# The second layer's attention with queries and keys turned in 32 by 32 blocks by VectorE

## The diff under test

It concerns the second layer's attention alone. VectorE turns queries and keys of a tile in 32 by 32 blocks in one instruction, from `raws` into the slots `QUERIES` and `OWN` of `turned`. In block q of 32 partitions there are then the channels of each head for the 32 positions of that quarter of the tile. Four transfers bring each quarter the keys of the other quarter of its sequence (`BEHIND` or `AHEAD`). The 64 score products of a tile (16 heads, 4 quarters) each take 18 rows and 32 weight columns of one row group, write the same 32 partitions of PSUM, and stream 64 columns; a product of one streamed column stands ahead of them. The PE transposes and ScalarE's two copies of queries and keys go. The order of the work in a step is changed on VectorE, ScalarE, GpSimd and TensorE.

```diff
+        raws = [room.over("qk").put("raw0", [P, 2, NH, HS]), qks0]
+        QUERIES, BEHIND, OWN, AHEAD = range(4)
+        turned = room.over("qks1").put("turned", [P, 4, NH, HS])
+        rests = [slice(q * HS, (q + 1) * HS) for q in range(P // HS)]
...
                                          dram[f"gate{l}0"][ds(SEQS * t + b, 1), :].broadcast_to([L, C])).then_inc(gate_in[v], 16)
+                    t = i - 1
+                    if not normed and within(t, T):
+                        sp.wait_ge(s["turn"], t + 1)
+                        for q in range(P // HS):
+                            sp.dma_start(turned[rests[q], BEHIND if q % 2 else AHEAD, :, :], turned[rests[q ^ 1], OWN, :, :]).then_inc(swapped, 16)
...
+                    pool.memset((qks if normed else raws)[u][:, :, :, HD:HS], 0.0).then_inc(s["init"], 1)
...
                         if within(i - 5, T):
                             add(i - 5, (u - 5) % TURN)
-                            factors(pool, res, s, i - 5)
+                        if within(i - 6, T):
+                            factors(pool, res, s, i - 6)
...
+                def blocks_turned(t, v):
+
+                    dve.wait_ge(s["qks"], t + 1)
+                    if isinstance(t, int) and t == 0:
+                        dve.wait_ge(s["init"], 2 + 2 * TURN)
+                    wait(dve, s["score"], 4 * t)
+                    dve.transpose(turned[:, :, :, :].rearrange("p (s n) h r -> p s n h r", n=2)[:, :, 0], raws[v][:, :, :, :]).then_inc(s["turn"], 1)
...
                     else:
-                        if within(i - 6, T):
-                            update(i - 6, (u - 6) % TURN)
-                            statistics(dve, res, s, bn, mv, idle_dve, 3, i - 6)
                         if within(i, T):
                             scaled_x(i)
...
+                        if within(i - 1, T):
+                            blocks_turned(i - 1, (u - 1) % 2)
+                        if within(i - 2, T):
+                            largest(i - 2)
+                        if within(i - 5, T):
+                            update(i - 5, (u - 5) % TURN)
                         if within(i - 4, T):
                             averaged(i - 4)
                         if within(i - 2, T):
-                            largest(i - 2)
                             subtract(i - 2)
+                        if within(i - 5, T):
+                            statistics(dve, res, s, bn, mv, idle_dve, 3, i - 5)
...
-                    wait(act, s["qTt"], t - 1)
-                    wait(act, s["kTt"], t - 1)
-                    act.activation(qks[v][:, :, :, 0:HD], heads(qp[:, :, 0:C]), ACT.Copy).then_inc(s["qks"], 1)
+                    wait(act, s["turn"], t - 1)
+                    act.activation(raws[v][:, :, :, 0:HD], heads(qp[:, :, 0:C]), ACT.Copy).then_inc(s["qks"], 1)
...
                     else:
-                        if within(i - 4, T):
-                            probabilities_out(i - 4, 1)
-                            probabilities_out(i - 4, 0)
-                        if within(i - 2, T):
-                            queries_out(i - 2)
-                        if within(i - 3, T):
-                            exp(i - 3)
-                        if within(i - 2, T):
-                            keys_out(i - 2)
                         if within(i, T):
                             normalise_x(i, u % 2)
                         elif ahead(i):
                             act.wait_ge(s["xT"], T)
                             act.wait_ge(s["rs"], 2 * GROUP)
                             norm(i - T - 1, (i - T - 1) % 2)
-                        if within(i - 5, T):
-                            split_o(i - 5)
+                        if within(i - 6, T):
+                            split_o(i - 6)
+                        if within(i - 4, T):
+                            exp(i - 4)
+                        if within(i - 2, T):
+                            slots(i - 2, u % 2)
                         if within(i - 1, T):
-                            slots(i - 1, (u - 1) % 2)
-                            values(i - 1, (u - 1) % TURN)
-                        if within(i, T):
-                            split_x(i)
-                        elif ahead(i):
-                            split(0, 0, i - T - 1)
+                            split_x(i - 1)
+                        elif ahead(i - 1):
+                            split(0, 0, i - T - 2)
+                        if within(i - 2, T):
+                            values(i - 2, (u - 2) % TURN)
+                        if within(i - 4, T):
+                            probabilities_out(i - 4, 0)
+                            probabilities_out(i - 4, 1)
                     if isinstance(i, int):
...
                     scores(1, s["score"])
+
+                def scores_by_block(t):
+
+                    pe.wait_ge(swapped, 16 * P // HS * (t + 1))
+                    if isinstance(t, int) and t == 0:
+                        pe.wait_ge(left["fed"], GROUP)
+                    wait(pe, s["sub"], t)
+                    pe.matmul(sp_[0:L, 1, 511:512], turned[0:HD, QUERIES, 0:2, :], turned[0:HD, OWN, 0, 0:1], start=True, stop=True)
+                    for h in range(NH):
+                        e, c = h % 4 // 2, (2 * (h // 4) + h % 2) * L
+                        for q in range(P // HS):
+                            r = slice(q * HS, q * HS + HD)
+                            keys = slice(BEHIND, BEHIND + 2) if q % 2 else slice(OWN, OWN + 2)
+                            mm = pe.matmul(sp_[rests[q], e, c:c + L], turned[r, QUERIES, h, :], turned[r, keys, h, :], start=True, stop=True)
+                            if h == NH - 1:
+                                mm.then_inc(s["score"], 1)
...
                         if within(i, T):
-                            vacated(i, ("kTe", 1, 2), ("prT1e", 1, 4), ("xs", 1, 1))
+                            vacated(i, ("prT1e", 1, 4), ("xs", 1, 1))
                             x_up(i, u % 2)
                         elif ahead(i):
-                            vacated(i, ("kTe", 1, 2), ("prT1e", 1, 4), ("xs", 1, 1))
+                            vacated(i, ("prT1e", 1, 4), ("xs", 1, 1))
                             crossed(i, 0)
                             group_up(i - T - 1)
+                        if within(i - 5, T):
+                            vacated(i, ("prT2e", 1, 4), ("olo", 1, 6))
+                            output_up(i - 5)
+                        if within(i - 1, T):
+                            qkv(i - 1, (u - 1) % 2, 1)
                         if within(i - 2, T):
-                            scores_even(i - 2)
+                            scores_by_block(i - 2)
                         if within(i - 4, T):
                             weighted(i - 4, u)
-                        if within(i - 2, T):
-                            scores_odd(i - 2)
                         if within(i - 3, T):
-                            vacated(i, ("olo", 1, 5), ("qTe", 1, 2), ("prT2e", 1, 4))
-                            probabilities_up(i - 3, 1)
-                            vacated(i, ("xs", 1, 0), ("kTe", 1, 2), ("prT1e", 1, 4))
+                            vacated(i, ("xs", 1, 0), ("prT1e", 1, 4))
                             crossed(i, 1)
                             probabilities_up(i - 3, 0)
+                            vacated(i, ("olo", 1, 5), ("prT2e", 1, 4))
+                            probabilities_up(i - 3, 1)
                         if within(i - 5, T):
                             project(i - 5)
-                        if within(i - 1, T):
-                            vacated(i, ("prT2e", 1, 3), ("olo", 1, 5), ("qTe", 1, 2))
-                            queries_up(i - 1, (u - 1) % 2)
-                            vacated(i, ("prT1e", 1, 3), ("xs", 1, 0), ("kTe", 1, 2))
-                            crossed(i, 1)
-                            keys_up(i - 1, (u - 1) % 2)
-                        if within(i, T):
-                            qkv(i, u % 2, 1)
-                        if within(i - 4, T):
-                            vacated(i, ("qTe", 1, 1), ("prT2e", 1, 3), ("olo", 1, 5))
-                            output_up(i - 4)
                         if within(i, T):
                             qkv(i, u % 2, 0)
```

More of the change, by code:

```diff
@@ L637, in one_layer @@
             "qTt", "kTt", "qTe", "kTe", "scoreA", "score", "mx", "sub", "exp", "prT1", "prT2", "prT1e", "prT2e", "pv", "rc", "o",
-            "oT", "ohi", "olo", "proj", "upd", "x", "bn", "ve", "rs", "nw")}
+            "oT", "ohi", "olo", "proj", "upd", "x", "bn", "ve", "rs", "nw", "turn")}
+        swapped = k.sem("swapped")
         rows_in = [k.sem(f"rows_in{u}") for u in range(2)]
@@ L755, in f_emit @@
                                      res["x"][:, ds(GROUP * (i - 2), GROUP), :]).then_inc(f["out"], 16)
-                sp.wait_ge(s["qTt"], T)
-                sp.wait_ge(s["kTt"], T)
+                if normed:
```

(6 more changed lines are left out.)

## The computation

```python
ada = silu(c) @ W_ada + b_ada        # one row for each sequence
shift_msa, scale_msa, gate_msa, shift_mlp, scale_mlp, gate_mlp = split(ada, 6)
h = layernorm(x) * (1 + scale_msa) + shift_msa
q, k, v = split(h @ W_qkv + b_qkv)   # 16 heads of 18 channels; the first layer also normalises q and k by head
attn = softmax(einsum('blhd,bmhd->bhlm', q * 18 ** -0.5, k))
x = x + gate_msa * (einsum('bhlm,bmhd->blhd', attn, v) @ W_proj + b_proj)
h = layernorm(x) * (1 + scale_mlp) + shift_mlp
x = x + gate_mlp * (gelu(h @ W_fc1 + b_fc1) @ W_fc2 + b_fc2)
```

## Where the time went without the edit

| what | before |
|---|---|
| time, median of 3 runs | 2204.69 us (2204.25 to 2206.34) |
| profiled execution, its own time | 2206.11 us |
| profiled execution, span | 2204.0 us |
| granted TensorE clock, mean | 0.983 |
| PE busy (TensorE matmul) | 2130.1 us, 97% |
| DVE busy (VectorE) | 1639.1 us, 74% |
| ACT busy (ScalarE) | 1358.6 us, 62% |
| POOL busy (GpSimd) | 968.3 us, 44% |
| chain that ended last: PE | 46% of the span |
| DMA issues: `l_gate`, 72.0 KB each, x256, issue to landing | 2.6 us median |
| DMA: packets; moved | 63515; 74.08 MB, mean 34 GB/s |

### One profiled run, no edit

The page is one execution under the profiler, slowest core; times in us unless marked ns, Lnnn a source line. Parts: engine busy times, 40 slices in busy tenths (PEclk is TensorE's granted clock), DMA queues, the critical chain, the costliest instruction groups (busy, mean ns, idle before and its releaser), DMA issues. The chain is left out here.

```text
span 2204.0 us, 68068 instructions
## 1 busy us (share of the span) xinstructions
PE 2130.1 (97%) x23773; PEld 1934.8 (88%) x23773; DVE 1639.1 (74%) x3594; ACT 1358.6 (62%) x3125; POOL 968.3 (44%) x1984
## 2 busy tenths in 40 slices
PE   5799999999999999999989999999998999999998
PEld 4689999999979888888878999999997899999997
DVE  7898888888877777777767776777776666666664
ACT  5798888888853333333358888888886433433331
POOL 4777777777733444444342333333333223233331
PEclk8899999999999999999999999999998999999999
DMA  8300000000010000000120000000000110111111
GB/s 274 104 20 22 18 20 19 18 21 18 22 26 23 22 11 21 21 21 12 45 65 13 21 16 19 16 17 18 16 19 21 33 44 27 38 43 43 43 42 34
DMA packets 63515, 74.08 MB, mean 34 GB/s; under 512 B 7136, under 2 KB 60264, under 8 KB 63412
## 3 DMA queue, kind: packets, MB, share of 16 engines
q1 hardware_dynamic: 62540, 71.22, 11.7%
q10 hardware_dynamic: 872, 1.48, 0.2%
HBM read 61.76 MB, written 10.91 MB: 33 GB/s over the span
## 5 line engine op out<-in xcount | busy, mean ns | idle before, releaser
L1305 ACT ACTIVATE l_hid<-qp,b 128x512 f32<-128x512 f32 x192 | 131.6, 685 | 382.7 <-PE qp L1508 382.7
L1060 DVE CAST l_h_hi<-l_hid 128x512 fp32r<-128x512 f32 x288 | 142.0, 493 | 250.7 <-ACT l_hid L1305 249.3
L210 POOL TENSOR_TENSOR rs<-ve,small 128x1 f32 (+1 forms) x192 | 139.9, 729 | 282.6 <-DVE ve L203 271.5
L1062 DVE TENSOR_TENSOR l_h_lo<-l_hid,l_h_hi 128x512 fp32r<-128x512 f32 x288 | 228.4, 793 | 9.9
L156 PE MATMUL qp<-wqkv_hi,l_x_hi 128*128 128x432 f32 x512 | 208.0, 406 | 12.8 <-ACT l_qk L1130 8.0
L157 PE MATMUL qp<-wqkv_lo,l_x_hi 128*128 128x432 f32 x512 | 186.8, 365 | 0.0
L802 POOL TENSOR_TENSOR l_x_lo<-l_xs,l_x_hi 128x256 fp32r<-128x256 f32 x128 | 93.5, 731 | 209.4 <-ACT l_x_rest L1106 209.3
L1407 PE MATMUL sp<-l_kT,l_qT 18*64 18x64 f32 x8192 | 178.2, 223 | 0.7 <-PE sp L1407 0.7
L1407 PEld LDWEIGHTS sp<-l_kT,l_qT 18*64 18x64 f32 x8192 | 142.8, 132 | 34.3 <-issue 27.3
L1521 PE MATMUL sp<-w_hi,l_h_lo 128*128 128x288 f32 x576 | 170.9, 297 | 0.0
L1519 PE MATMUL sp<-w_hi,l_h_hi 128*128 128x288 f32 x576 | 170.5, 296 | 0.0
(11 more groups left out here) (216 smaller groups left out, 6614.3 us busy)
## 6 DMA issues: line engine op xcount, KB each, us to landing
l_gate<-gate SPq DMA_DIRECT2D x256, 72.0 KB, 2.6
l_fgate<-gate SPq DMA_DIRECT2D x64, 288.0 KB, 4.2
x<-in_x SPq DMA_DIRECT2D x8, 1152.0 KB, 8.7
out_x<-x SPq DMA_DIRECT2D x16, 576.0 KB, 5.1
first_m_lo_raw<-in_mod_w SPq DMA_DIRECT2D x4, 864.0 KB
w_lo_raw<-in_fc_w SPq DMA_DIRECT2D x6, 432.0 KB, 4.4
w_lo_raw<-in_fc_w SPq DMA_DIRECT2D x4, 576.0 KB, 5.8
wqkv_rest<-qkv_rows SPq DMA_DIRECT2D x128, 6.8 KB
```

What stands on the lines that cost most here:

```text
L1062: dve.tensor_tensor(h_lo[:, m % 3, :], hid[:, m % 3, :], h_hi[:, m % 3, :], ALU.subtract).then_inc(f["hlo"], 1)
```

## On the chip

Change in run time: +0.92%.

| | before | after |
|---|---|---|
| time, median of 6 runs | 2205.06 us (2204.25 to 2206.82) | 2227.15 us (2219.89 to 2230.18) |
| ratio | | 1.0092, 95% interval 1.0082 to 1.0102 |
| profiled execution, span | 2204.0 us | 2225.8 us |
| granted TensorE clock, mean | 0.983 | 0.978 |

The change cost 22 us. The page of the kernel after first: busy time, a queue of instructions with its packets and megabytes, and the new transfers among the DMA issues.

A forecast was written before the change was run, and what follows sets the result against it. TensorE was taken as the bound: 8.57 - 0.88 - 1.24 + 1.9 = 8.35 us a tile, 8.4 us with the one-column product. That is 0.17 x 64 = 11 us less, about 2194 us, range 2163 to 2232 us.

The forecast's parts named there:

- one steady period: Second layer's attention, TensorE's chain: 8.57 us a tile before, some 8.4 us after, applied to all 64 tiles.
- The product of one streamed column: TensorE, ahead of a tile's scores: adds some hundredths of a microsecond, taking the sum from 8.35 to 8.4 us.
- the steady gain of 0.17 us a tile: TensorE's period in the second layer's attention: falls from 8.57 to some 8.4 us, 11 us less over 64 tiles.
- the score products: TensorE, a tile's scores: 64 products as 128 instructions of 15 ns each take 1.9 us, in place of 1.24 us.
- one drain in place of two: TensorE's scores: each half ended with a drain before, now one serves all; the reason given for 15 ns an instruction.
- The block transposition: VectorE, each tile: turning 1,024 elements costs about a maximum's 1,214 ns; VectorE reaches about 7.8 us with gaps, below TensorE.
- four transfers: Between turning and scores of a tile: four of 64 KB take 3.5 us; with scores and turning 6.6 us, inside a period.
- The strongest way to the other side: TensorE's scores: instructions keep 19 ns, the period is 8.93 us and the time 2228 us; chance of slower 0.34.

## Afterwards

### Why the prediction was wrong

- **The outcome.** Forecast were 2194 us, 11 us faster; measured were 2227.15 us, 22 us slower (ratio 1.0092, interval 1.0082 to 1.0102). The time lies inside the range of 2163 to 2232 us, on the other side of no change.
- **The main cause.** The change gives TensorE 64 score products a tile in place of 32. In the 24 steps that are straight-line code (and, for 0.4 us, in the first pass of the loop) TensorE then runs out of instructions: it pauses 10.1 us in all, in 14 pauses, none before, and every pause ends 1.24 to 1.62 us behind the landing of a 16,384-byte packet of instructions. Behind some of them its granted clock falls to 1.2 of 2.4 GHz for several microseconds; over the two stretches named next it is there for 27.4 us, against 7.7 us before. The first 13 periods of the second attention took 123.3 us in place of 113.4, the last 6 took 61.8 in place of 51.5, and the 44 looped periods between took the same 376.6 us. With half as many score instructions of twice the columns in those steps alone, everything else of the change kept, the kernel took 2207.3 us; in its fastest execution, of 2201.4 us, the pauses were down to 0.3 us and the two stretches took 111.2 and 49.8 us. Conversely, the kernel before with its score products split in two in those steps alone, and nothing else changed, got 5.6 us of such pauses and took 2222.55 us.
- **The step that failed.** The prediction worked out one steady period and multiplied by 64 tiles. Sixteen of the 64 tiles have their scores in straight-line steps, and there the price of a tile is not the steady one. Nothing in the sum stood for the supply of instructions or for the clock behind a pause; they made most of the 20.2 us by which the first 13 and the last 6 periods grew: TensorE was idle for 8.9 us more in them and, at the lower clock, busy for 11.3 us more.
- **A term that was mis-sized.** The product of one streamed column was put at some hundredths of a microsecond, in a period of 8.4 us. It took 0.20 us, as two instructions of 0.10 us, and the period was 8.56 us. With it left out and its waits moved one instruction earlier the period was 8.36 us, so even the steady gain of 0.17 us a tile that was forecast went to this one instruction; that kernel took 2207.17 us. The Trainium skill, "TensorEngine Tiling (Array Packing)", section "Instruction Overhead", states that a matmul with one free element has the same latency as one of 60. The trace agrees that one column isn't cheap, but not that it costs the same: on the path each of its two instructions took 0.10 us, and one of a score product with 64 columns 0.015 us, in a row of 128. It has 64 weight columns where those have 32; what made it dearer is open.
- **Right in size, by luck: the score products.** 1.9 us were estimated from 15 ns an instruction; they took 1.92 us. The reason given, a price by the instruction with one drain in place of two, was not the mechanism: 32 products of 128 columns took 1.88 us, so it is the streamed columns that cost, and no run shows a drain. Splitting the old kernel's products in all tiles cost 0.76 us a tile, near the 0.68 of the new layout.
- **Right: in the loop VectorE, ScalarE and the transfers stay off the path.** The block transposition took 1,246 ns (1.2 us estimated), and four transfers landed 2.45 us after the first was issued (3.5 us estimated). With the transfers left out the steady period stayed at 8.56 us. In the straight-line steps they weren't free: the kernel then took 2218.67 us, some 8 us less, and 6.1 us of pauses stayed.
- **The strongest way to the other side** named 2228 us and came within 1 us of the time, but for a reason that did not occur: it had the score instructions at 19 ns and the period at 8.93 us. The agreement is by chance.
- **What the trace shows of the supply, and what stays open.** The pauses come with more instructions of TensorE in straight-line steps and go with fewer, and the packets of the instruction queue move with them (65 to 73 and back). In the seven kernels with doubled or widened scores all 51 pauses in this attention end 1.21 to 1.66 us behind the landing of such a packet, and from the second pass of the loop on there is neither a packet nor a pause. What fills the time between a landing and TensorE's next instruction is open, and so is why some pauses are followed by the lower clock and others are not. The Trainium skill, "Runtime: NRT & Kernel Launch", section "Instruction fetch mechanics", says that an engine's instructions are refilled in blocks of 16 KiB and that the cost of this is mostly hidden. The block size agrees with the trace, where every packet of the queue has 16,384 bytes; that it is hidden doesn't hold here, where pauses of up to 1.4 us stood in the chain, and the measurement decides.

### What to carry to other kernels

Price straight-line prologues and epilogues of a pipelined loop apart from the loop: many short matmuls there can outrun the supply of instructions, and the lower clock behind a pause can cost as much again (10.1 us of pauses, 20.2 us lost here). Look for pauses marked issue and for the packets of the instruction queue just ahead of them. Compare a change by counting both the streamed columns and the instructions of TensorE: the small products of this kernel were paid by columns in the loop, and in straight-line code by number as well. And a placeholder instruction on the engine that sets the pace has a price to be read from the trace before it is called free.

### What the runs showed that was not expected

- Leaving out one product of one streamed column brought 0.20 us a tile, 8.8 us over 44 periods.
- The block transposition of 128 x 1,024 float32 elements on VectorE took 1,246 ns, near the 1,185 ns of a maximum over as many.
- In the run with all products split, five of the 44 looped periods took 10.9 to 11.0 us in place of 9.3, though TensorE had no wait in the loop; the granted clock stands at the lower level for 3.4 us in each of them. What brought it down is open.
- The kernel before repeated within 3 us in its first six runs (2204.25 to 2206.82) and within 7 us in 25 others (2202.71 to 2209.47), the kernel after within 10 us (2219.89 to 2230.18), and the run with wide products in the straight-line steps alone within 10 us as well (2201.37 to 2211.85), but with wide products everywhere ten runs lay within 1.4 us (2203.11 to 2204.49). Why is open.
